# The last stage's first block computed inside attention's last unit instead of after it

## The chip, the core and the metric

The kernel runs on one core of a Trainium2 chip, in one launch. The metric is device time in microseconds (us); the time is the median of several runs of the same program. The core has five engines that run their own instruction lists and meet only at semaphores: PE (TensorE: matmuls, transposes), DVE (VectorE), ACT (ScalarE), POOL (GpSimd) and SP (SyncE, which here issues every DMA).

## The reference, cut to what matters

Two transformer-like layers over x of shape 4 x 2048 x 256 (float32):

```python
xn = _layernorm(x)
x = x + _L0_attn_ref(xn, ...) + _L0_ffn_ref(xn, ...)     # 16 heads of 16, softmax attention; gated feed-forward
xn = _layernorm(x)
x = x + _L1_attn_ref(xn, ...) + _L1_ffn_ref(xn, ...)     # 8 heads of 64, a scan over time; three merged matrices and tanh
```

In the first attention each output row is `softmax(q k) v` over 2048 keys, for 64 (batch, head) pairs, and then `out @ w_out.T + b_out`.

## The kernel before, in words

The program has three stages, separated by a barrier of all five engines (`end_phase`: each engine adds to `phase_done` and waits until all five have).

**Stage 1** normalises, projects and rotates q and k, and stores them and the residual to scratch memory in HBM. **Stage 2** is attention over 64 heads in 64 *units*; a unit is two heads by half of the 2048 queries. A unit walks 16 key tiles (`kt`), taken in pairs: per tile PE makes four score blocks (`scores`, L653) into a ring of three PSUM banks, ACT takes the exponential of each (`exponentials`, L864) and so frees its bank, and PE weighs the values with them (`weigh`, L666, issued in bursts two tiles later) into bank 7. PE also computes the scores of later units a second way, for row maxima (`max_scores`, L644) into banks 3 to 6, which DVE reduces; these run some tiles ahead, so in the second part of unit 62 and in the whole of unit 63 (the last) there are none, banks 3 to 6 are unused and DVE is free. At key tile 2 of the next unit ACT copies bank 7 out (`copy_output`, L792, tile `o_head`), and SP stores it to `scratch_o`: 16 rows of values and, as row 17, the softmax sums. The sums are not divided out in stage 2.

**Stage 3** works over 16 blocks of 512 tokens. For a block `c`, SP loads the attention values (`a_raw`), the reciprocals of the sums spread over partitions (`a_sum`) and the residual (`xc`); POOL multiplies (`attention_normal`, L1366), ACT rounds to a high part (`attention_hi`, L792, tile `a_hi`), POOL makes the low part (`attention_lo`, L1371); PE projects with the two parts (`project_out`, 24 matmuls, L581 on `w_hi_out`), DVE adds the residual and finds the norm (`residual`, `roots`), ACT normalises (`residual_normal`, L918, tile `xn`), PE transposes (`xn_transposes2`, 8, L555), ACT and DVE split the result (`evacuate_t2`, `norm_lo`), and PE starts the q projection (L581 on `xn_hi`). In a running step `c` the projection, norm and transposes of block c + 1 and the loads and normalising of block c + 2 are mixed in. The first block has nothing to be mixed into: its whole sequence stands between the barrier and step 0 ("the head").

The reciprocals take their own way, over HBM: SP gathers the sums (L489), DVE inverts them (L1147), SP writes them to `scratch_r` (L492), and `load_heads` reads them from there. The last two heads' sums exist only after unit 63; SP fetches them after the barrier (L524), DVE inverts them (L1234) and SP writes them (L527).

SP executes its list in order, so a wait in it holds every DMA behind it; the same is true of POOL and ACT. In steps 0 and 1 of stage 3 the orders that matter are: SP, the loads of block c + 2; POOL, `attention_normal(c+2)`, `output_lo(c-1)`, `attention_lo(c+2)`; ACT, the four q copies (L947), `output_hi(c-1)`, `attention_hi(c+2)`, the gate (L956), then `lg` (L959), the logits whose transposes PE issues next but one projection.

Of the kernel before, what the change touches and what calls it, by code (L numbers as in the profile page):

```python
# [7 lines left out]
F32R = mybir.dt.float32r  # L8
# [6 lines left out]
P = 128  # L15
B, S, D = 4, 2048, 256
# [22 lines left out]
def build(nc, a, out):  # L39
# [12 lines left out]
    with top:  # L52
# [6 lines left out]
        def allocator(stack):  # L59
# [65 lines left out]
        o2_lo, o2_hi = sb("o2_lo", [P, IT, CH]), sb("o2_hi", [P, IT, CH])  # L125
# [3 lines left out]
        xn2_lo = [sb(f"xn2_lo{p}", [P, DT, CH]) for p in range(2)]  # L129
        q2 = [sb(f"q2{p}", [P, IT, CH]) for p in range(2)]  # L130
# [10 lines left out]
        stats2 = [sb(f"stats2{i}", [P, TT, 6]) for i in range(2)]  # L141
        mv2 = sb("mv2", [P, 2, TT, 2])
        nt2 = sb("nt2", [P, 2, 2, TT])
# [17 lines left out]
        recip = wa[:, :, :, :].rearrange("p m k n -> p (m k n)")[:, 0:NG * S // P]  # L161
# [41 lines left out]
            sem("consts2_ready"), sem("sums_in"), sem("recip_ready"), sem("recip_out"))  # L203
# [64 lines left out]
        ring3 = Ring(ring1.used, lambda x, k: bank3[x[0]][x[2]], [("op", 0, 0), ("op", 0, 1), ("t", 0, 0), ("t", 0, 1)]  # L268
# [62 lines left out]
        def run_units(eng, unit):  # L331
            unit(0, 0)
            with eng.Fori(0, LOOP) as turn:
                for j in range(1, PERIOD + 1):
                    unit(turn, j)
            for j in (1, 2, 3):
                unit(LOOP, j)

# [42 lines left out]
        def _(sp):  # L381
# [90 lines left out]

            def unit(turn, j):
                if j > 0:
                    store_output(turn, j - 1)
# [9 lines left out]

            for j in range(3):
                sp.wait_ge(o_stored[j], 64 * (NU // 3) + OPEN_DMA)
            sp.wait_ge(weights_split, len(weight_shapes))
            sp.dma_start(recip[0:2 * NG - 4, :],  # L489
                         scratch_o[0:NG - 2, HD, :].rearrange("g (u q) -> g u q", u=2)).then_inc(sums_in, 16)  # L490
            sp.wait_ge(recip_ready, 1)
            sp.dma_start(scratch_r[0:NG - 2, :].rearrange("g (u q) -> g u q", u=2), recip[0:2 * NG - 4, :])\  # L492
                .then_inc(recip_out, 16)
# [4 lines left out]

            def load_x(turn, c):
                src = scratch_x[bass.ds(turn * S + c * CH, CH), :]  # L500
                sp.dma_start(xc[c % NC][:, :, :], src.rearrange("(t p) d -> p t d", p=P)).then_inc(x1_loaded[c % NC], 16)

            def load_heads(turn, c):
                for ct in range(DT):
                    g = (turn + c // NC) * H + ct * 8
                    cols = slice(c % NC * CH, (c % NC + 1) * CH)
                    sp.dma_start(a_raw[c % 2][:, ct, :], scratch_o[bass.ds(g, 8), 0:HD, cols]).then_inc(heads_loaded[c % 2], 16)
                    sp.dma_start(a_sum[c % 2][:, ct, :], scratch_r[bass.ds(g, 8), cols].unsqueeze(1)
                                 .to_broadcast([8, HD, CH])).then_inc(heads_loaded[c % 2], 16)
# [10 lines left out]
            for c in range(1, NC):  # L520
                load_x(0, c)

            last_row = scratch_r[NG - 2:NG, :].rearrange("g (p q) -> g p q", p=P // 2)
            sp.dma_start(last_sums[:, :], scratch_o[NG - 2:NG, HD, :].rearrange("g (p q) -> g p q", p=P // 2))\  # L524
                .then_inc(sums_in, 16)
            sp.wait_ge(recip_ready, 2)
            sp.dma_start(last_row, last_sums[:, :]).then_inc(recip_out, 16)  # L527
            sp.wait_ge(recip_out, 32)
# [928 lines left out]
```

## Time and profile before

| | |
|---|---|
| median of 3 runs | 3617.05 us (3614.4 to 3621.43) |
| the profiled execution, own time | 3625.76 us |
| its span, first to last instruction | 3623.7 us |
| PE busy, share of the span | 95% |
| DVE, ACT, POOL busy | 90%, 73%, 19% |
| mean granted TensorE clock | 0.971 |

The profile shows one execution. Busy shares are means over three stages with different limits; the stretch around the barrier between stages 2 and 3, at about 2990 to 3041 us, is what the change works on. PE busy is modelled from issue times, so a busy PE is not PE at its peak.

### The profile page before, as it was taken

The page shows a single profiled execution, that of the slowest core. Times are in us where ns is not written, and L with a number is a line of the kernel's source. Part 1 is how long each engine was busy: PE and PEld are TensorE (multiplying, and loading weights), DVE is VectorE, ACT ScalarE, POOL GpSimd, SP SyncE. Part 2 cuts the span into 40 slices and gives each one's busy share as a digit, 9 for nine tenths or more (in the row PEclk, how much of TensorE's full clock was granted, in tenths as well). Part 3 has the DMA queues.
Part 4 walks back from the last instruction along what each step waited for, and adds up shares of the span by engine and source line. Part 5 has one row for each costly group of instructions (what it writes and reads, how often), then busy time and mean ns, then how long its engine had stood idle before and what let it go on. Part 6 is the DMA issues. An engine that isn't in the chain of part 4 may idle for free.

```text
span 3623.7 us, 81863 instructions
## 1 busy us (share of the span) xinstructions
PE 3435.1 (95%) x29136; PEld 1792.5 (49%) x29136; DVE 3257.0 (90%) x6288; ACT 2628.3 (73%) x4874; POOL 671.2 (19%) x384
## 2 busy tenths in 40 slices
PE   7999699999999999999999999999999995999996
PEld 4665344444444444444444444444444444878785
DVE  7888499999999999999999999999999953778785
ACT  2233158888888888888887888888888893555553
POOL 6888410000000000000000000000000002455554
PEclk9999779999999999999999999999999997999998
DMA  4444501121111121111121111112111102112110
GB/s 142 133 133 126 130 14 24 23 40 25 23 24 24 23 37 27 24 23 24 23 34 28 26 23 24 23 24 36 29 23 23 24 13 75 42 65 69 50 59 24
DMA packets 91915, 159.12 MB, mean 44 GB/s; under 512 B 18568, under 2 KB 54664, under 8 KB 85120
## 3 DMA queue, kind: packets, MB, share of 16 engines
q1 hardware_dynamic: 91520, 153.86, 19.8%
q8 instruction: 247, 4.05, 0.5%
q14 instruction: 148, 1.21, 0.1%
HBM read 93.01 MB, written 60.82 MB: 42 GB/s over the span
## 4 chain that ended last, share of the span: by engine, by line
PE 73%; issue 7%; POOL 6%; DVE 4%; POOLq 3%; ACT 3%; DVEq 2%; DMA 1%; ACTq 0%; SPq 0%
PE psum L666 31%; PE psum L644 21%; PE psum L653 18%; POOLq L1314 3%; PE psum L581 2%; POOL r_cos L1315 1%; POOL x_in L1323 1%; POOL parts L1319 1%; POOL r_sin L1313 1%; DVE stats L1155 1%; DVE psum L1214 1%; POOL x_dif L1302 1%; ACT xn L918 1%; ACT z L918 1%; DVEq L1245 1%
## 5 line engine op out<-in xcount | busy, mean ns | idle before, releaser
L1091 DVE TENSOR_REDUCE max_part<-psum 128x1 f32<-128x512 f32 x4096 | 2469.4, 677 | 57.7 <-PE psum L644 57.6
L864 ACT ACTIVATE probs<-psum 128x512 f32<-128x512 f32 x4096 | 2155.2, 598 | 327.7 <-PE psum L653 322.8
L644 PE MATMUL psum<-k_stk,q_stk 48*128 48x512 f32 x4096 | 1495.5, 457 | 44.6 <-DMA k_stk<-scratch_k 32.1
L653 PE MATMUL psum<-q_stk,k_stk 50*128 50x512 f32 x4096 | 1460.7, 451 | 0.0
L666 PE MATMUL psum<-probs,v_head 128*32 128x340 f32 (+3 forms) x16384 | 1211.5, 391 | 0.1
L644 PEld LDWEIGHTS psum<-k_stk,q_stk 48*128 48x128 f32 x4096 | 659.8, 187 | 579.3 <-issue 428.0
L653 PEld LDWEIGHTS psum<-q_stk,k_stk 50*128 50x128 f32 x4096 | 651.2, 185 | 434.5 <-ACT probs L864 384.7
L666 PEld LDWEIGHTS psum<-probs,v_head 128*32 128x32 f32 x16384 | 377.4, 109 | 464.7 <-issue 442.7
L1351 POOL COPY v_head<-v_all 128x512 f32 (+1 forms) x32 | 19.6, 614 | 2346.0 <-ACT o_head L792 2346.0
L792 ACT ACTIVATE parts<-r_cos 128x512 fp32r<-128x512 f32 x64 | 40.1, 627 | 262.1 <-POOL r_cos L1315 262.1
L1040 DVE SCALAR_TENSOR_TENSOR x_mix<-x_dif,mu,xn_t 128x512 f32<-128x512 f32 x64 | 105.9, 1713 | 45.3 <-POOL x_dif L1302 39.2
L947 ACT ACTIVATE q<-psum,col 128x512 f32<-128x512 f32 x64 | 44.2, 690 | 132.2 <-PE psum L581 132.2
L562 PE MATMUL psum<-xn_t,w_qk 128*128 128x512 f32 x256 | 115.0, 602 | 4.4 <-DMA wf_v<-in_wf_v 4.4
L1366 POOL TENSOR_TENSOR a_raw<-a_raw,a_sum 128x1024 f32<-128x1024 f32 x16 | 38.4, 2398 | 308.3 <-DMA a_sum<-scratch_r 308.3
L1319 POOL TENSOR_TENSOR parts<-r_cos,parts 128x512 fp32r<-128x512 f32 x64 | 94.0, 1479 | 0.0
L1313 POOL TENSOR_TENSOR r_sin<-r_sin,sin_t 128x512 f32<-128x512 f32 x64 | 81.4, 1271 | 48.1 <-DVE r_sin L1059 48.1
L572 PE MATMUL psum<-wf_v,k_act 128*128 128x256 f32 x256 | 59.5, 385 | 31.2 <-ACT k_act L847 31.2
L581 PE MATMUL psum<-w_hi_o,o_hi 128*128 128x256 f32 x256 | 73.9, 289 | 15.6 <-POOL o_lo L1376 15.6
L1315 POOL TENSOR_TENSOR r_cos<-r_cos,r_sin 128x512 f32<-128x512 f32 x64 | 85.1, 1330 | 9.6 <-issue 0.9
L1376 POOL TENSOR_TENSOR o_lo<-o,o_hi 128x2048 fp32r<-128x2048 f32 x16 | 73.6, 4599 | 59.8 <-ACT o_hi L792 59.8
L562 PEld LDWEIGHTS psum<-xn_t,w_qk 128*128 128x128 f32 x256 | 49.4, 193 | 60.8 <-issue 60.0
L792 ACT ACTIVATE o_hi<-o 128x2048 fp32r<-128x2048 f32 x16 | 30.7, 1917 | 62.8 <-DVEq L1284 62.7
(150 smaller groups left out, 3295.3 us busy)
## 6 DMA issues: line engine op xcount, KB each, us to landing
q_stk<-scratch_q SPq DMA_DIRECT2D x192, 128.0 KB, 6.1
k_stk<-scratch_k SPq DMA_DIRECT2D x192, 128.0 KB, 7.9
scratch_q<-parts SPq DMA_DIRECT2D x32, 512.0 KB, 3.6
scratch_k<-parts SPq DMA_DIRECT2D x32, 512.0 KB, 3.8
scratch_o<-o_head SPq DMA_DIRECT2D x256, 34.0 KB
x_in<-in_x SPq DMA_DIRECT2D x16, 512.0 KB, 3.9
scratch_x<-x_in SPq DMA_DIRECT2D x16, 512.0 KB, 2.9
a_raw<-scratch_o SPq DMA_DIRECT2D x32, 256.0 KB
```

Source lines behind the costliest of these rows:

```text
L562: last = mm(dst, weights[:, kt, cols], moving[:, kt, offset:offset + CH], start=(kt == 0), stop=(kt == n_k - 1))
L581: last = mm(dst, stationary(i, k).bitcast(F32R), moving(m, k).bitcast(F32R), start=(n == 0), stop=(n == len(pairs) - 1))
L644: mm(psum[:, NST + n % NMX, :], q_stk[buffer(u)][rows, q0:q0 + P].bitcast(F32R), k_stk[buffer(u)][rows, k0:k0 + 512].bitcast(F32R), start= ...
L653: mm(psum[:, n % NST, :], k_stk[buffer(j)][rows, kt * P:(kt + 1) * P].bitcast(F32R), q_stk[buffer(j)][rows, q0:q0 + 512].bitcast(F32R), st ...
L666: last = mm(psum[32 * c:32 * c + 32, 7, q0:q1], v_head[buffer(j)][:, score_head(c), kt, :], probs[kt % NP][:, c * 512 + q0:c * 512 + q1], ...
L864: nc.scalar.activation(probs[kt % NP][:, c * 512:(c + 1) * 512], psum[:, n % NST, :], ACT.Exp, scale=HD ** -0.5).then_inc(st_free[n % NST], 1)
L1040: last = v.scalar_tensor_tensor(x_mix[p][:, which, ct, :], x_dif[:, ct, :], mu[:, which, ct:ct + 1], xn_t[p][:, ct, 0:CH], ALU.mult, ALU.add)
L1091: v.tensor_reduce(max_part[g_off % 3][:, row, chunk:chunk + 1], psum[:, NST + n % NMX, :], AX.X, ALU.max)\
L1313: g_.tensor_tensor(r_sin[j][:, :], r_sin[j][:, :], sin_t[:, c * CH:(c + 1) * CH], ALU.mult)
L1314: pool.drain()
L1315: g_.tensor_tensor(r_cos[j][:, :], r_cos[j][:, :], r_sin[j][:, :], ALU.add).then_inc(rot_ready, 1)
L1319: g_.tensor_tensor(parts[j][:, 1, :].bitcast(F32R), r_cos[j][:, :], parts[j][:, 0, :], ALU.subtract).then_inc(lo_ready, 1)
```

## The change

The head of stage 3 is taken out from behind the barrier and put into stage 2's units 62 and 63.

- SP, at the start of unit 62's part of its list (`load_nearly_all`): gathers the sums of the first 48 heads, loads `a_raw` for blocks 0 and 1 and `xc` for blocks 0 to 3. At the start of unit 63's part (`divide_nearly_all`): waits for DVE's reciprocals, writes them, waits for the write, loads `a_sum` for blocks 0 and 1.
- The sums are now inverted in three pieces: 48 heads, 14 heads (after unit 62's output is stored), and the last 2.
- ACT in unit 63: `attention_hi` of blocks 0 and 1 ahead of key tiles 6 and 8, `residual_normal(0)` ahead of key tile 14, `evacuate_t2(0)` after the last exponential.
- PE in unit 63: `first_projection` (the 24 matmuls of `project_out`) after the pair of key tiles 8 and 9, into banks 3 and 4; the 8 transposes ahead of the last three bursts, into banks 5 and 3.
- DVE and POOL do their parts of the head before the barrier; `roots` uses bank 6 there.
- The last two heads' sums (`divide_last`) move from ahead of step 0 to SP's list behind step 0's loads; DVE's reciprocal of them moves to the end of its step 0.
- Buffers that the head writes are allotted lower, in what stage 2 no longer reads (`v_all`).

```diff
+            def load_nearly_all():
+                sp.wait_ge(v_ready, NU // 2)
+                sp.wait_ge(weights_split, len(weight_shapes))
+                for j in range(3):
+                    sp.wait_ge(o_stored[j], 64 * (NEARLY // 3) + OPEN_DMA)
+                sp.dma_start(recip, scratch_o[0:NEARLY, HD, :].rearrange("g (u q) -> g u q", u=2)).then_inc(sums_in[0], 16)
+                load_raw(0, 0)
+                load_raw(0, 1)
+                for c in range(NC):
+                    load_x(0, c)
+            def divide_nearly_all():
+                sp.wait_ge(recip_ready[0], 1)
+                sp.dma_start(scratch_r[0:NEARLY, :].rearrange("g (u q) -> g u q", u=2), recip).then_inc(recip_out[0], 16)
+                sp.wait_ge(recip_out[0], 16)
+                load_sums(0, 0)
+                load_sums(0, 1)
             def unit(turn, j):
+                if is_last(turn, j + 1):
+                    load_nearly_all()
+                if is_last(turn, j):
+                    divide_nearly_all()
...
-            sp.wait_ge(recip_out, 16)
-            load_heads(0, 0)
-            load_x(0, 0)
-            load_heads(0, 1)
...
             def step(segment, turn, c):
                 if there(segment, c + 2):
                     sp.wait_ge(xn2_ready, turn * NC + (c + 1))
-                    load_heads(turn, c + 2)
+                    load_raw(turn, c + 2)
+                    load_sums(turn, c + 2)
+                if segment == "head" and c == 0:
+                    divide_last()
...
+            def first_projection():
...
+                project_out(Banks(pe, ring3, "head", 0), 0, 0)
...
+                    if is_last(turn, j) and kt == 8:
+                        first_projection()
             run_units(pe, unit)
+            xn_transposes2(Banks(pe, ring3, "head", 0), 0, 0)
...
+                    if is_last(turn, j) and kt in (6, 8):
+                        attention_hi(0, (kt - 6) // 2)
+                    if is_last(turn, j) and kt == 14:
+                        residual_normal(0, 0)
...
             run_units(act, unit)
+            evacuate_t2(Banks(act, ring3, "head", 0), 0)
             copy_output(LOOP, 3)
```

Three places in the order of the built programs.

ACT, from the output copy at key tile 2 of unit 63 to the gate of step 0; `probs` are the exponentials. Before:

```order
L792 ACTIVATE o_head<-psum 128x512
L864 ACTIVATE probs<-psum 128x512 x56
L792 ACTIVATE o_head<-psum 128x512
L792 ACTIVATE a_hi<-a_raw 128x1024
L918 ACTIVATE xn<-xc,nt 128x256 x4
L792 ACTIVATE xn_hi<-psum 128x512 x2
L792 ACTIVATE a_hi<-a_raw 128x1024
L947 ACTIVATE q<-psum,col 128x512 x4
L792 ACTIVATE a_hi<-a_raw 128x1024
L956 ACTIVATE gate<-q,half_aug 128x512 x4
```

Now:

```order
L831 ACTIVATE o_head<-psum 128x512
L903 ACTIVATE probs<-psum 128x512 x16
L831 ACTIVATE a_hi<-a_raw 128x1024
L903 ACTIVATE probs<-psum 128x512 x8
L831 ACTIVATE a_hi<-a_raw 128x1024
L903 ACTIVATE probs<-psum 128x512 x24
L924 ACTIVATE xn<-xc,nt 128x256 x4
L903 ACTIVATE probs<-psum 128x512 x8
L831 ACTIVATE xn_hi<-psum 128x512 x2
L831 ACTIVATE o_head<-psum 128x512
L985 ACTIVATE q<-psum,col 128x512 x4
L831 ACTIVATE a_hi<-a_raw 128x1024
```

Two `a_hi`, one `xn` group and the two `xn_hi` moved from behind the last output copy to between and behind the exponentials.

PE at the end of unit 63, from the last scores to the first q matmul, now (before, the transposes of `xn` and, ahead of them, the 24 matmuls on `w_hi_out` and `w_lo_out` stood behind the last weighing):

```order
L686 MATMUL psum<-q_stk,k_stk 128x512 x2
L699 MATMUL psum<-probs,v_head 32x342 x4
L588 MATMUL psum<-ident,xn 128x128 x8
L699 MATMUL psum<-probs,v_head 32x340 x4
L699 MATMUL psum<-probs,v_head 32x172 x4
L699 MATMUL psum<-probs,v_head 32x170 x4
L699 MATMUL psum<-probs,v_head 32x342 x4
L614 MATMUL psum<-xn_hi,w_hi_q 128x512
```

The q projection now stands directly behind the weighing, with only the barrier between them.

SP from the barrier on, with its waits; the last two heads' sums are `last_sums`, and the four DMAs of a block are two `a_raw` and two `a_sum`. Before, the sums and then the loads of blocks 2 and 3:

```order
L524 DMA last_sums<-scratch_o 128x1x32
L527 DMA scratch_r<-last_sums 128x32 [waits recip_ready]
L507 DMA a_raw<-scratch_o 128x1x512 [waits xn2_ready,recip_out]
L508 DMA a_sum<-scratch_r 128x1x512
L507 DMA a_raw<-scratch_o 128x1x512
L508 DMA a_sum<-scratch_r 128x1x512
L507 DMA a_raw<-scratch_o 128x1x512 [waits xn2_ready]
L508 DMA a_sum<-scratch_r 128x1x512
```

Now:

```order
L490 DMA a_raw<-scratch_o 128x1x512 [waits o_stored0,xn2_ready,phase_done]
L490 DMA a_raw<-scratch_o 128x1x512
L496 DMA a_sum<-scratch_r 128x1x512 x2
L553 DMA last_sums<-scratch_o 128x1x32
L556 DMA scratch_r<-last_sums 128x32 [waits recip_ready2]
L490 DMA a_raw<-scratch_o 128x1x512 [waits xn2_ready,recip_out2,recip_out1]
L490 DMA a_raw<-scratch_o 128x1x512
L496 DMA a_sum<-scratch_r 128x1x512 x2
```

The wait for the last reciprocals moved from ahead of block 2's loads to between block 2's and block 3's.

## Rows read from the trace of the kernel before

**Rows 1.** The page: busy time by engine; a DMA's size and us to landing.

```profile
PE 3435.1 (95%) x29136; PEld 1792.5 (49%) x29136; DVE 3257.0 (90%) x6288; ACT 2628.3 (73%) x4874; POOL 671.2 (19%) x384
...
scratch_x<-x_in SPq DMA_DIRECT2D x16, 512.0 KB, 2.9
```

**Rows 2.** Busy by stretch: stretch, length, engines, granted clock, DMA share, GB/s.

```profile
2953.00:2990.50 37.50, 37.37 (x350) 14.82 (x350) 6.55 (x1) 34.09 (x65) 0.00 (x0) 1.00 0.08 26
2990.50:2999.40 8.90, 0.00 (x0) 0.00 (x0) 0.00 (x0) 0.60 (x1) 0.00 (x0) 0.70 0.12 43
...
3033.20:3041.30 8.10, 8.09 (x24) 6.39 (x25) 0.35 (x1) 2.19 (x4) 2.37 (x1) 0.67 0.29 83
```

**Rows 3.** The chain that ended last, around the barrier: start, us, what.

```profile
2992.15 7.11 DMA scratch_o<-o_head
...
3001.43 8.53 DMA a_sum<-scratch_r
...
3016.28 5.39 PE psum L581 x24
...
3027.66 2.08 ACT xn L918 x4
...
3033.21 18.09 PE psum L581 x78
```

**Rows 4.** The same chain in unit 63: the first scores of three pairs.

```profile
2955.74 0.43 PE psum L653 x2
...
2960.52 0.43 PE psum L653 x2
...
2965.02 0.44 PE psum L653 x2
```

**Rows 5.** ACT in order of time, unit 63, key tile 2.

```profile
2957.18 0.60 ACT L792 ACTIVATE o_head<-psum 128x512 f32<-128x512 f32 x1
```

**Rows 6.** PE in order of time, step 0: first of 24, and what follows them.

```profile
3041.31 0.28 PE L581 MATMUL psum<-w_hi_out,a_hi 128*128 128x256 f32 x1
...
3044.14 0.39 PE L581 MATMUL psum<-xn_hi,w_hi_k 128*128 128x512 f32 x1
```

**Rows 7.** The chain in step 0: a projection after `lg`, four of eight transposes.

```profile
3052.29 1.59 PE psum L581 x6
...
3059.95 0.45 PE psum L555 x4
```

**Rows 8.** DVE in order of time, units 62 and 63.

```profile
2941.26 0.15 DVE L1144 TENSOR_TENSOR v_bias<-v_scale,col 128x4 f32<-128x4 f32 x1
2978.57 6.55 DVE L1147 RECIPROCAL wa<-wa 124x1024 f32<-124x1024 f32 x1 [37.16 <-DMA wa<-scratch_o]
```

**Rows 9.** Busy by stretch, while 62 heads' sums are loaded.

```profile
2967.00:2978.00 11.00, 11.00 (x100) 4.30 (x103) 0.00 (x0) 10.43 (x21) 0.00 (x0) 1.00 0.13 48
```

**Rows 10.** SP's DMA issues in order of time, head and step 0.

```profile
3033.62 0.36 SPq L527 DMA_DIRECT2D scratch_r<-last_sums  x1
3035.07 0.63 SPq L507 DMA_DIRECT2D a_raw<-scratch_o  x1
...
3057.56 0.60 SPq L507 DMA_DIRECT2D a_raw<-scratch_o  x1
```

**Rows 11.** DVE in order of time, end of step 0.

```profile
3073.65 1.28 DVE L1227 SCALAR_TENSOR_TENSOR o<-psum,gate 128x512 f32<-128x512 f32 x2
```

**Rows 12.** POOL in order of time, start of step 1.

```profile
3066.93 2.35 POOL L1366 TENSOR_TENSOR a_raw<-a_raw,a_sum 128x1024 f32<-128x1024 f32 x1 [0.49 <-DMA a_sum<-scratch_r]
```

**Rows 13.** ACT in order of time, step 1.

```profile
3077.51 1.04 ACT L792 ACTIVATE a_hi<-a_raw 128x1024 fp32r<-128x1024 f32 x1
3078.46 2.56 ACT L956 ACTIVATE gate<-q,half_aug 128x512 f32<-128x512 f32 x4
3085.75 0.60 ACT L959 ACTIVATE lg<-psum 128x512 f32<-128x512 f32 x1 [4.73 <-PE psum L767]
```

**Rows 14.** Busy by stretch, after PE waited 4.2 us in step 1.

```profile
3068.80:3072.60 3.80, 3.75 (x10) 2.93 (x11) 3.75 (x7) 0.69 (x1) 0.48 (x1) 0.56 0.00 0
```

More of the change, by code:

```diff
@@ L701, in _, with project_out, xn_transposes2 @@
             pe.wait_ge(w12_free, 2)
+            def project_out(banks, turn, c):
+                pe.wait_ge(at_ready, turn * NC + (c + 1))
+                for pair in range(2):
+                    by_token2(banks, ("op", c, pair), pair, (a_hi[c % 2], a_lo[c % 2]), "out", DT)
+            def xn_transposes2(banks, turn, c):
+                pe.wait_ge(xn2_ready, turn * NC + (c + 1))
+                for ct in range(DT):
+                    transposes(banks, ("t", c, ct), xn2, lambda src, t: src[:, t, ct * P:(ct + 1) * P])
+            def first_projection():
+                end = max_number(NU, 0, 0)
+                for n in range(end - NMX, end):
+                    pe.wait_ge(mx_free[n % NMX], n // NMX + (1 + OPEN))
+                pe.wait_ge(weights_split, len(weight_shapes))
+                project_out(Banks(pe, ring3, "head", 0), 0, 0)
             def unit(turn, j):
@@ L871, in copy_output, with attention_hi, evacuate_t2, normalise2 @@
                 copy(o_head[j % 3][:, :], psum[:, 7, :]).then_inc(po_free[j % 3], 1)
+            def attention_hi(turn, c):
+                act.wait_ge(at_full, turn * NC + (c + 1))
+                copy(a_hi[c % 2][:, :, :].bitcast(F32R), a_raw[c % 2][:, :, :]).then_inc(at_hi_ready, 1)
+            def evacuate_t2(banks, c):
+                for ct in range(DT):
+                    item = ("t", c, ct)
+                    copy(xn2_hi[c % 2][:, ct, :].bitcast(F32R), banks.arrived(item)).then_inc(xn2_hi_ready, 1)
+            def normalise2(dst, src, i):
+                for t in range(TT):
+                    last = nc.scalar.activation(dst[:, t, :], src[:, t, :], ACT.Identity,
+                                                bias=nt2[:, 1, i, t:t + 1], scale=nt2[:, 0, i, t:t + 1])
+                return last
+            def residual_normal(turn, c):
+                act.wait_ge(roots_ready, turn * NC + (c + 1))
+                normalise2(xn2, xc[c % NC], 0).then_inc(xn2_ready, 1)
             def unit(turn, j):
@@ L908, in output_hi @@
                 copy(o2_hi[:, :, :].bitcast(F32R), o2[:, :, :]).then_inc(o2_hi_ready, 1)
-            def evacuate_t2(banks, c):
-                for ct in range(DT):
-                    item = ("t", c, ct)
-                    copy(xn2_hi[c % 2][:, ct, :].bitcast(F32R), banks.arrived(item)).then_inc(xn2_hi_ready, 1)
-            def normalise2(dst, src, i):
-                for t in range(TT):
-                    last = nc.scalar.activation(dst[:, t, :], src[:, t, :], ACT.Identity,
-                                                bias=nt2[:, 1, i, t:t + 1], scale=nt2[:, 0, i, t:t + 1])
-                return last
-            def residual_normal(turn, c):
-                act.wait_ge(roots_ready, turn * NC + (c + 1))
-                normalise2(xn2, xc[c % NC], 0).then_inc(xn2_ready, 1)
             def output_normal(turn, c):
@@ L928, in output_normal @@
                 normalise2(z2, z2, 1).then_inc(z2_ready, 1)
-            attention_hi(0, 0)
-            residual_normal(0, 0)
-            evacuate_t2(banks, 0)
-            attention_hi(0, 1)
             def step(segment, turn, c):
@@ L1284, in step @@
                 dve.drain().then_inc(o2_full, 1)
+                if segment == "head" and c == 0:
+                    dve.wait_ge(sums_in[2], 16)
+                    v.reciprocal(last_sums[:, :], last_sums[:, :]).then_inc(recip_ready[2], 1)
             run_dense(dve, SEG3, step)
```

113 lines of the change are left out of this document (54 added, 59 removed).

## The prediction

> **What bounds the kernel now.** I read the page first: PE is busy 95% of the span and POOL 19% [rows 1]. That mean says nothing of the barrier, so I cut the span into stretches there. In the last attention unit PE is busy 37.37 of 37.5 us and ACT 34.09: both nearly full [rows 2]. Then PE does nothing for 8.9 us, and the granted clock falls to a mean of 0.70 over that stretch [rows 2].
>
> The chain of waits tells why [rows 3]: the last output's store lands at 2992.15 + 7.11 = 2999.26; only then do the loads start; the reciprocals land 8.53 us after their issue; POOL, ACT and POOL again prepare the block; PE's 24 matmuls take from 3016.28 to 3021.67, at the lower clock; DVE's norm and ACT's 2.08 us follow; and the q projection starts at 3033.21. From landing to q projection are 33.95 us in which only one block is worked on. This stretch, not PE's 95%, is what the change can win.
>
> **What is removed.** The barrier stays, and so does the store ahead of it, since SP still waits for the last output. Behind the barrier PE now finds its q operands ready. I allow 0.15 us from landing to the first matmul. Removed: 33.95 - 0.15 = 33.8 us. The q projection itself should not change: it runs 8.1 us at a mean clock of 0.67 [rows 2], having begun at the lower of the two levels (1.2 GHz), and after 8.9 us of idle PE it will begin there again.
>
> **What is added in unit 63.** The same work now stands between scores and exponentials. Pieces on engines with room (DVE, and POOL, at 19%) cost nothing as long as their results come in time; those on ACT and PE do not, as both are nearly full.
>
> How much of a piece on ACT is absorbed, one row group shows. The pair of key tiles with the output copy takes 2960.52 - 2955.74 = 4.78 us, the next pair 2965.02 - 2960.52 = 4.50 [rows 4]. The copy lasts 0.60 [rows 5] and costs 0.28, so 0.32 is absorbed. I take 0.32 off each piece:
>
> - `attention_hi(0)`, 1.04 us [rows 13]: 0.7.
> - `attention_hi(1)`: 0.7, and a wait. POOL runs low part 0, then product 1, 2.35 us each [rows 12], and can begin only when ACT's copy 0 ends. That is 4.7 us; between the two copies lie 8 exponentials, 4.5 us less what the ring catches up. With the handovers I take 0.5. Together 1.2.
> - `residual_normal`, 2.08 us [rows 3]: 1.8.
> - the 24 matmuls at the full level (2.4 GHz): 3044.14 - 3041.31 = 2.8 us [rows 6]. Three filled score banks can cover 3 x 0.56 = 1.7 of ACT's time, but PE itself is full, so I take all of it.
> - the 8 transposes: 2 x 0.45 = 0.9 [rows 7], in a stretch in which PE has nothing but weighing left, so all of it.
> - `evacuate_t2` on ACT, two copies of 0.6, lies beside PE's last weighing: nothing. If that cover failed, 1.2.
>
> Sum 0.7 + 1.2 + 1.8 + 2.8 + 0.9 = 7.4 us. Bounds: from below half of ACT's pieces (as the copy cost about half), 2.0, 1.1 for the matmuls if the banks cover the rest, and no transposes: 3.1. From above every piece in full, 1.0 + 1.5 + 2.1 + 2.8 + 0.9, and 2.6 for a late `a_sum` (next): 10.9.
>
> **Does `a_sum` come in time?** ACT wants product 0 ahead of key tile 6: after the copy at 2957.18 [rows 5] come 0.6 and 16 exponentials at 4.50 / 8, so at 2966.8. DVE is done with maxima and constants at 2941.41 and inverts for 6.55 us [rows 8], to 2948.0. SP then writes 384 KB and waits. The rows give two paces. A load of such rows moves 48 GB/s at a DMA share of 0.13, some two of 16 engines [rows 9], so 8.2 us; other DMAs of 512 KB into HBM land in 2.9 us [rows 1]. Four loads of a block need 3066.93 - 3057.56 = 9.4 us from first issue to POOL's start [rows 10, 12], and POOL 2.35. So product 0 is ready between 2948.0 + 0.3 + 2.9 + 9.4 + 2.4 = 2963.0 and 2968.3 plus some handovers, say 2969.4: 3.8 early to 2.6 late. I take no delay, as the first block's two loads are half of the four.
>
> A rule bears on which pace holds. In the rows the gathering of 62 heads uses some two engines [rows 9]. The Trainium skill, "DMA: Bandwidth & Descriptors", section "Why a DMA increments its semaphore by 16 and not by 1", says that such a DMA runs on the largest number of engines up to 16 that divides the slowest dimension of both sides. For 62 that is 2, which the row bears out; for 48 heads it would be 16. By the rule the write is fast and the delay 0; by the 48 GB/s row the sum would be up to 2.6 us worse.
>
> Where PE needs the low part, after tiles 8 and 9, POOL has made it about 4 us before. The norm chain behind the 24 matmuls was 6.0 us in the old head (3021.67 to 3027.66) [rows 3], against about 15 exponentials (8.4 us) until key tile 14: hidden. SP's early loads stand behind unit 62's shift values and ahead of unit 61's store, which DVE's maxima and PE do not wait for.
>
> **What is added in step 1.** Here lies the price that is easy to overlook. `divide_last` now stands in SP's list between the loads of blocks 2 and 3, and it waits for a reciprocal that DVE makes only at the end of its step 0. Behind it wait block 3's loads; behind those POOL's product 3; behind that ACT's `attention_hi(3)`; and behind that, in ACT's order, the gate and `lg`, which PE's transposes in step 1 need.
>
> In the times of the old trace: DVE ends step 0 at 3074.93 [rows 11]; drain, reciprocal and issue 0.5; write and wait 3035.07 - 3033.62 = 1.45 [rows 10]. So block 3's loads are issued at 3076.9 instead of 3057.56. With 9.4 to POOL's start and 2.35 for the product, ACT starts the copy at 3088.7 instead of 3077.51. The gate follows after 0.95 and takes 2.56 [rows 13]: `lg` starts at 3092.2 instead of 3085.75, 6.4 us later. PE has one projection of 1.59 us [rows 7] to do meanwhile, against 0.6 for `lg` and a handover, so 0.6 of slack are used up: 5.8 us. DVE's softmax waits for those transposes at once, so nothing in the step gives it back.
>
> And PE idles for those 5.8 us. After its wait of 4.2 us in step 1 the next 3.8 us ran at a mean clock of 0.56 [rows 14]; at half speed 3.4 us of work lose about 1.6. I add 1.6. Step 1 together: 7.4. Bounds: nothing, if something else were late there anyway; and 5.8 + 3 = 9 with a longer slow stretch.
>
> **The sum.** 33.8 - 7.4 - 7.4 = 19.0 us. The profiled execution takes 3625.76 us, 2.1 of it outside its span, and would take 3606.8. It was 8.7 us slower than the median of the runs, 3617.05; a sum of stretches near one barrier does not scale with that, so I take the 19 off the median: 3598. Bounds of this case: 33.8 - 10.9 - 9 = 14 and 33.8 - 3.1 - 4 = 27 (4 in step 1 if the clock costs nothing and PE's slack is 2.4 us), so 3590 to 3603.
>
> **The rivals.**
> - *The wait in step 1 is hidden.* If ACT and PE have more slack there than the rows show, the gain is 33.8 - 7.4 = 26.4: 3591. For it speaks that ACT idles 4.73 us ahead of `lg` [rows 13]; against it that this idle time is less than the delay of 11.2 us of the copy ahead of it.
> - *`a_sum` or the sums come late in unit 63.* Each us after 2966.8 is one of ACT's, and a PE wait of some us costs a slow stretch as well. At 6 us late and 3 for the clock: 33.8 - 7.4 - 9 - 7.4 = 10: 3607. Against it: even the slow pace is 2.6 late.
> - *Slower than before.* The same chain, far later: ACT stands in its list at `attention_hi(0)` and all exponentials behind it. It decides when the delay passes 19 us, so with product 0 after about 2986, 38 us after the reciprocal, where the rows give 15 to 21. Say 30 us late: 3617.05 + 11 = 3628.
> - *The change does not do what it says*: PE still waits behind the barrier, for `norm_lo`, which DVE does after the reciprocals of 14 more heads. Those need unit 62's output in HBM and a gathering. If that ended 25 us behind the exponentials, the gain would be gone: 3617. But it can be issued some 30 us ahead of the end, and one gathering fills a stretch of 11 [rows 9].
>
> **How the numbers follow.** Chances: forecast 0.58, hidden wait 0.20, late sums 0.12, no gain 0.05, slower 0.05. The time is the likeliest case's, 3598. The range covers the forecast, the hidden wait and most of the late sums, with the runs' own spread of some 3 us: 3587 to 3608. About 0.2%, 7.2 us, is what a measurement of this kernel can tell from no change; the first two cases and nearly all of the third are beyond it: faster 0.90, same 0.05, slower 0.05.
>
> **What the profile after would show.** Right: the q matmuls start within half a us of the barrier, some 7 us later than 2999.4; ACT shows no idle time ahead of `attention_hi(0)`, under 1 us ahead of `attention_hi(1)`; unit 63 is about 7 us longer; SP issues block 3's loads after a write of `last_sums` at the end of step 0; ACT waits for POOL ahead of the copy in step 1, and PE idles some 6 us ahead of the transposes of `lg`, with the clock at half behind it. Wrong: a wait of several us in unit 63 ahead of a copy or the 24 matmuls, or steps 0 and 1 as long as before.

## The result, and the profile after

| | before | changed |
|---|---|---|
| median, both kernels run on the same chip, 8 runs each | 3620.11 us (3614.4 to 3623.64) | 3602.62 us (3597.22 to 3609.42) |
| ratio to before, 95% interval | | 0.9954 (0.9943 to 0.9965) |
| the profiled execution: own time, span | 3625.76, 3623.7 us | 3607.64, 3605.6 us |

The medians differ by 17.5 us, where 19.0 were forecast; the ratio makes the kernel 0.46% faster. The measured 3602.62 lies inside the range of 3587 to 3608 and 4.6 us above the 3598 that was named: 1.5 us are the smaller gain, and 3.1 us are the median of before, 3620.11 here and 3617.05 in the forecast. The two profiled spans differ by 18.1 us. I follow those 18.1 us through the trace.

The busy shares of the page moved hardly at all, and tell as little of the change as before [rows 1]:

```profile
PE 3449.4 (96%) x29136; PEld 1803.4 (50%) x29136; DVE 3259.3 (90%) x6289; ACT 2626.4 (73%) x4874; POOL 671.7 (19%) x384
```

The chain that ended last, in the changed kernel, from unit 63 to step 1 (start, us, what):

```profile
2980.44 3.61 PE psum L614 x24
...
2999.70 1.90 PE psum L588 x8
...
3005.48 7.01 DMA scratch_o<-o_head
3012.57 17.16 PE psum L614 x78
...
3053.88 1.45 DMA scratch_r<-last_sums
...
3057.33 6.25 DMA a_sum<-scratch_r
...
3063.65 2.38 POOL a_raw L1406
```

**Behind the barrier.** The last store lands at 3005.48 + 7.01 = 3012.49 and the q projection starts at 3012.57, 0.08 us later. From the last output copy (3003.89) to that start are 8.68 us; before they were 42.63 (3033.21 - 2990.58). The difference is 33.95, where 33.8 were forecast. The output copy before:

```profile
2990.58 0.60 ACT L792 ACTIVATE o_head<-psum 128x512 f32<-128x512 f32 x1 [1.45 <-PE psum L666]
```

**In unit 63.** ACT in order of time (start, us, what, and in brackets its idle time ahead and who ended it):

```profile
2959.48 0.61 ACT L831 ACTIVATE o_head<-psum 128x512 f32<-128x512 f32 x1
...
2968.77 1.06 ACT L831 ACTIVATE a_hi<-a_raw 128x1024 fp32r<-128x1024 f32 x1
...
2974.63 1.06 ACT L831 ACTIVATE a_hi<-a_raw 128x1024 fp32r<-128x1024 f32 x1 [0.53 <-POOL a_raw L1406]
...
2984.56 3.04 ACT L903 ACTIVATE probs<-psum 128x512 f32<-128x512 f32 x6 [4.31 <-PE psum L686]
...
2993.36 2.06 ACT L924 ACTIVATE xn<-xc,nt 128x256 f32<-128x256 f32 x4
...
3003.89 0.60 ACT L831 ACTIVATE o_head<-psum 128x512 f32<-128x512 f32 x1 [1.66 <-PE psum L699]
```

From output copy to output copy the unit takes 3003.89 - 2959.48 = 44.41 us, against 33.41 before: +11.0, where 7.4 were forecast. The starts of the exponentials say where. Between the first exponentials of one pair of key tiles and of the next lie, for pairs 1 to 7, and from the start of the eighth to the copy:

| pair | 1 | 2 | 3 | 4 | 5 | 6 | 7 | last to copy |
|---|---|---|---|---|---|---|---|---|
| before, us | 4.75 | 4.53 | 4.51 | 4.51 | 4.51 | 4.51 | 4.51 | 5.85 |
| changed, us | 4.76 | 4.53 | 5.23 | 5.88 | 8.97 | 4.52 | 6.24 | 8.57 |
| what is new there | | | copy 0 | copy 1 | 24 matmuls | | norm | transposes |

The stretches (start:end, length, busy us and instructions of PE, weight load, DVE, ACT and POOL, granted clock, DMA share, GB/s) show what the two largest additions have in common; the last three are from stage 3:

```profile
2975.00:2978.30 3.30, 2.44 (x27) 0.97 (x19) 0.00 (x0) 3.30 (x7) 2.36 (x1) 1.00 0.02 5
2978.30:2981.70 3.40, 3.40 (x20) 1.82 (x17) 0.00 (x0) 1.39 (x3) 0.00 (x0) 0.50 0.00 0
2985.00:2998.70 13.70, 12.48 (x113) 4.94 (x109) 5.61 (x24) 12.88 (x27) 0.00 (x0) 1.00 0.04 10
2998.70:3002.20 3.50, 3.50 (x24) 1.87 (x20) 0.69 (x1) 2.16 (x4) 0.00 (x0) 0.51 0.00 0
...
3012.50:3015.80 3.30, 3.23 (x8) 2.56 (x9) 0.00 (x0) 0.18 (x1) 0.00 (x0) 0.50 0.27 66
3066.90:3070.10 3.20, 0.01 (x1) 0.00 (x0) 0.16 (x1) 3.15 (x6) 3.20 (x1) 1.00 0.00 0
3070.10:3073.90 3.80, 3.77 (x12) 2.81 (x12) 1.39 (x8) 3.32 (x7) 2.74 (x2) 0.55 0.01 2
```

Twice in unit 63 the granted clock stands at 0.50, the lower of the two levels (1.2 of 2.4 GHz), for 3.4 us each (a *fall* from here on): in the pair with the 24 matmuls, after a stretch in which PE was idle 0.86 of 3.3 us (behind copy 1), and in the transposes, after one in which it was idle 1.22 of 13.7 (behind the norm). Before, all of unit 63 ran at 1.00 [rows 2]. Copy 0, as long as copy 1, left PE idle for only 0.22 us, and no fall followed it; ahead of copy 1 ACT also waited 0.53 us for POOL.

**In step 1.** SP's DMA issues in order of time, then ACT's:

```profile
2950.40 0.33 SPq L513 DMA_DIRECT2D scratch_r<-wa  x1
2953.41 2.53 SPq L496 DMA_DIRECT2D a_sum<-scratch_r  x4
...
3012.65 1.28 SPq L490 DMA_DIRECT2D a_raw<-scratch_o  x2
...
3053.88 0.38 SPq L556 DMA_DIRECT2D scratch_r<-last_sums  x1
3055.38 1.27 SPq L490 DMA_DIRECT2D a_raw<-scratch_o  x2
```

```profile
3066.06 1.06 ACT L831 ACTIVATE a_hi<-a_raw 128x1024 fp32r<-128x1024 f32 x1 [8.81 <-POOL a_raw L1406]
3067.02 2.55 ACT L994 ACTIVATE gate<-q,half_aug 128x512 f32<-128x512 f32 x4
3069.47 0.57 ACT L997 ACTIVATE lg<-psum 128x512 f32<-128x512 f32 x1
```

Block 3's loads are issued at 3055.38, behind the write of the last sums; before they followed block 2's by some 22 us [rows 10]. ACT now waits 8.81 us for POOL ahead of the copy, and no longer ahead of `lg`, where it had 4.73 [rows 13]. PE waits 3.23 us ahead of the transposes of `lg`, and then the clock is at 0.50 for 3.4 us (3070.43 to 3073.84). From the transposes of `lg` in step 0 to those in step 1 are 37.99 us (33.39 before), to those in step 2 another 35.43 (33.54): +4.6 and +1.9. Since step 0 is 0.9 us shorter (from q's start to its transposes 19.58, before 20.51), the clean measure is from q's start to the transposes of step 2: 93.00 us for 87.44, +5.6, where 5.8 + 1.6 = 7.4 were forecast.

The two parts of that 7.4 can be told apart with experiment 1 below, which has the same stretches at the lower clock at the barrier and in step 1 (6.8 us each) and not the wait. Against it step 1 takes 3.5 us more and step 2, in which the 3.4 us at 0.50 lie, 1.8 more. So the wait cost 3.5 where 5.8 were forecast, and the clock behind it 1.8 where 1.6 were. `lg` starts 56.9 us after q (52.5 before), 4.4 later and not 6.4: the loads are issued 42.8 us after q instead of 43.7, and they take 8.3 us to POOL's start instead of 9.4.

**The account.** Unit 63 begins 2.3 us later (2957.18 became 2959.48; nothing is changed ahead of it but SP's loads, and among the later kernels of this study, alike up to there, that copy stands anywhere from 2949.6 to 2958.4). Unit 63 costs 11.0; the barrier gives 33.95; steps 0 to 2 cost 5.6; two steps of stage 3 where its loop turns take 36.8 instead of 38.5, -3.5; the rest is 0.4 in small differences. 2.3 + 11.0 - 33.95 + 5.6 - 3.5 + 0.4 = -18.15. The -3.5 is the clock again. In the trace of before each of these two steps ends with 3.4 us at 0.50 (from 3256.95 and from 3396.90), each behind a wait of PE of 2.0 us; in the changed kernel neither does. Of the 20 such steps in the ten traces of the changed kernel and its variants one ends so, in experiment 7, and it takes 38.56. No part of the change works in these steps. Whether chance or the new program keeps the clock up there is not shown, as before has a single trace.

### The profile page after: what moved, and what is told of

The parts are those of the page before. It is cut to its first block, busy times and chain, and to the rows that moved or that the text cites. A ratio compares the mean times of both kernels' runs of the same rounds, so it can differ in the third digit from the quotient of the medians.

```text
span 3605.6 us, 81836 instructions
## 1 busy us (share of the span) xinstructions
PE 3449.4 (96%) x29136; PEld 1803.4 (50%) x29136; DVE 3259.3 (90%) x6289; ACT 2626.4 (73%) x4874; POOL 671.7 (19%) x384
## 4 chain that ended last, share of the span: by engine, by line
PE 73%; issue 7%; POOL 6%; DVE 4%; ACT 3%; POOLq 3%; DVEq 2%; DMA 1%; ACTq 0%; SPq 0%
PE psum L699 31%; PE psum L677 21%; PE psum L686 18%; POOLq L1356 3%; PE psum L614 2%; POOL r_cos L1357 1%; POOL x_in L1365 1%; POOL parts L1361 1%; POOL r_sin L1355 1%; POOL x_dif L1344 1%; DVE psum L1251 1%; DVE stats L1192 1%; ACT xn L924 1%; ACT z L924 1%; DVEq L1190 1%
## 5 line engine op out<-in xcount | busy, mean ns | idle before, releaser
L605 PE MATMUL psum<-wf_v,k_act 128*128 128x256 f32 x256 | 67.9, 425 | 22.8 <-ACT k_act L886 22.8
L1217 DVE TENSOR_TENSOR xc<-psum,xc 128x512 f32<-128x512 f32 x32 | 20.9, 687 | 64.4 <-PE psum L614 54.9
```

## The experiments

The theory after the result: the price in step 1 is that of the place of `divide_last` in SP's list; the extra price in unit 63 is the clock, which falls after short idle times of PE that long ACT pieces cause. The rival: the pieces themselves cost more than their rows say. All kernels are edits of the changed kernel; each ratio is to the kernel before, run on the same chip. The median of before was 3620.11 us beside the changed kernel, 3618.49 beside 1, 2, 3 and 5, 3621.07 beside 4, 6, 7 and 8, and 3618.22 beside 9.

| kernel | median us | ratio (95%) | unit 63 | copy to q | step 1 / 2 | lower clock in unit 63, us |
|---|---|---|---|---|---|---|
| before | 3620.11 | 1 | 33.41 | 42.63 | 33.39 / 33.54 | 0 |
| changed | 3602.62 | 0.9954 (0.9943, 0.9965) | 44.41 | 8.68 | 37.99 / 35.43 | 3.4 + 3.4 |
| 1 sums after loads | 3597.43 | 0.9931 (0.9917, 0.9945) | 46.95 | 8.70 | 34.52 / 33.61 | 6.8 + 6.8 |
| 2 second copy late | 3603.24 | 0.9948 (0.9934, 0.9962) | 43.11 | 8.68 | 38.27 / 35.25 | 6.8 |
| 3 transposes last | 3604.37 | 0.9952 (0.9938, 0.9965) | 41.79 | 8.68 | 38.11 / 35.46 | 3.4 |
| 4 barrier without store | 3594.63 | 0.9935 (0.9922, 0.9948) | 44.41 | 2.22 | 38.73 / 35.05 | 3.4 + 3.4 |
| 5 loads only | 3616.87 | 0.9991 (0.9977, 1.0005) | 42.75 | 25.07 | 37.99 / 35.69 | 20.5 |
| 6 short pieces | 3600.66 | 0.9944 (0.9931, 0.9957) | 39.45 | 8.66 | 37.89 / 35.75 | 0 |
| 7 loads only, short pieces | 3610.9 | 0.9972 (0.9962, 0.9983) | 33.94 | 25.82 | 38.14 / 35.99 | 0 |
| 8 all three | 3584.96 | 0.9899 (0.9885, 0.9914) | 39.45 | 0.69 | 35.12 / 33.61 | 0 |
| 9 all, block 2 early | 3583.65 | 0.9896 (0.988, 0.9913) | 39.44 | 0.68 | 34.48 / 33.62 | 0 |

Unit 63 is measured from output copy to output copy, a step between the transposes of `lg`. Both, and the clock, are from one trace of each kernel. The intervals of 1, 2, 3, 4 and 6 overlap that of the changed kernel, so a gain of one of these edits is read from its trace; 8 and 9 are clear of it.

**1. The last sums behind block 3's loads.**

```diff
-                if segment == "head" and c == 0:
+                if segment == "head" and c == 1:
                     divide_last()
```

> One edit to the changed kernel: SP divides the last two heads' sums behind block 3's loads, not between block 2's and block 3's. Theory (the wait for DVE's reciprocal holds block 3's loads, and so lg in step 1): block 3's loads are issued some 24 us after the first q matmul, as before the change, in place of 42.8; from the lg transposes of step 0 to those of step 1 it is 33.4 us again (before the change 33.39, changed kernel 37.99), and to step 2's 33.5 (33.54 and 35.43). Time 3603 - 6.5 = 3596. Rival (step 1 is longer for another reason, such as the clock behind the barrier or the new order of the loads): 38.0 and 35.4 stay, and the time is 3603.

SP's issues, and ACT's, of this kernel in steps 0 and 1:

```profile
3032.76 1.24 SPq L490 DMA_DIRECT2D a_raw<-scratch_o  x2
...
3035.32 0.54 SPq L553 DMA_DIRECT2D last_sums<-scratch_o  x1
3050.66 0.38 SPq L556 DMA_DIRECT2D scratch_r<-last_sums  x1
```

```profile
3053.86 1.04 ACT L831 ACTIVATE a_hi<-a_raw 128x1024 fp32r<-128x1024 f32 x1
3054.80 2.56 ACT L994 ACTIVATE gate<-q,half_aug 128x512 f32<-128x512 f32 x4
3062.08 0.60 ACT L997 ACTIVATE lg<-psum 128x512 f32<-128x512 f32 x1 [4.72 <-PE psum L806]
```

Block 3's loads are issued ahead of the sums, the copy waits for nothing, and `lg` again waits 4.72 us for its projection, as before [rows 13]. From q's start to the transposes of step 2 are 87.56 us: 5.4 of the 5.6 us are gone (step 0 is 1.1 us shorter than before and step 1 1.1 longer; the stretch at 0.50 lasts 2.9 us from q's start instead of 5.3, and 6.8 in step 1 instead of 3.4). The median is 5.2 us below the changed kernel's, though in the profiled execution unit 63 was 2.5 us longer (both falls of the clock lasted 6.8 us). The price in step 1 was the place in SP's list.

**2. The second copy behind the exponentials.** `attention_hi(0, 1)` leaves key tile 8 and follows `evacuate_t2`:

```diff
-                    if is_last(turn, j) and kt in (6, 8):
-                        attention_hi(0, (kt - 6) // 2)
+                    if is_last(turn, j) and kt == 6:
+                        attention_hi(0, 0)
...
             evacuate_t2(Banks(act, ring3, "head", 0), 0)
+            attention_hi(0, 1)
```

> One edit to the changed kernel: ACT's rounding copy for block 1 stands behind the last exponentials, not ahead of key tile 8. Theory (ACT's wait for POOL and the copy left PE without scores to make, the granted clock fell, and the 24 matmuls and the tiles around them ran at the lower level): the pair of tiles 6 and 7 takes 4.5 us (changed kernel 5.88), no stretch at the lower clock at the 24 matmuls, the pair of tiles 8 and 9 with them takes 4.5 + 2.8 = 7.3 (changed kernel 8.97); unit 63 from copy to copy 41.4 in place of 44.4; time 3600. Rival (the 24 matmuls bring the low clock with them, or the ring alone does): 4.5 for the first pair, but 9.0 stays for the second; unit 63 43.0; time 3601.5.

The pair with the 24 matmuls, and the stretch in the last one:

```profile
2972.70:2980.30 7.60, 7.60 (x65) 4.69 (x65) 1.19 (x2) 4.26 (x9) 0.41 (x1) 1.00 0.01 2
2992.80:2999.60 6.80, 6.80 (x43) 3.08 (x47) 1.07 (x2) 3.95 (x8) 0.00 (x0) 0.50 0.00 0
```

Without copy 1 PE has no idle time ahead of the matmuls, the clock stays at 1.00, and the two pairs take 4.52 and 7.54, 2.8 us less than the 14.85 of the changed kernel. So the matmuls alone cost 3.0 at the full level. But the fall behind the norm lasted 6.8 us here instead of 3.4, and the last part took 10.05 instead of 8.57 (in experiment 1, where it also lasted 6.8 us but copy 1 was not there, 9.61). Unit 63 is 1.3 us shorter, and the time is no better than the changed kernel's.

**3. The transposes behind the last weighing.** `xn_transposes2` follows the three bursts, and `evacuate_t2` the output copy.

```diff
             run_units(pe, unit)
-            xn_transposes2(Banks(pe, ring3, "head", 0), 0, 0)
             for third in range(3):
                 burst(LOOP, 3, KT - 2, third)
+            xn_transposes2(Banks(pe, ring3, "head", 0), 0, 0)
...
+            copy_output(LOOP, 3)
             evacuate_t2(Banks(act, ring3, "head", 0), 0)
-            copy_output(LOOP, 3)
```

> One edit to the changed kernel: PE transposes the norm behind the last weighing, and ACT copies the last output out ahead of the two high parts. Theory (the barrier is set by the last output's store, so what stands ahead of that store costs and what stands behind it costs nothing): from the start of the last pair of tiles to the last output copy 5.9 to 6.2 us in place of 8.57, as before the change (5.85); store, barrier and q follow by the same 8.7; time 3603 - 2.5 = 3600.5. Rival (the transposes were hidden, and the last pair is longer for the clock alone): 7.7 to 8.6, time 3602 to 3603.

```profile
2974.50:2982.00 7.50, 6.87 (x56) 4.49 (x56) 1.16 (x2) 4.10 (x9) 2.36 (x1) 1.00 0.00 0
...
2995.40:2998.80 3.40, 3.40 (x30) 1.27 (x26) 0.00 (x0) 1.48 (x3) 0.00 (x0) 0.50 0.00 0
```

The last part takes 7.39 instead of 8.57, with a fall of 3.4 us in both: the transposes' place costs 1.2 us (at the lower clock, where the eight take 1.90). The rest of the surplus (7.39 against 5.85, 1.5 us) we put down to the fall, which came though no transpose stood there; 3.4 us at half speed in a PE shown busy would lose 1.7 at most. No trace has the norm in one piece without a fall, so the 1.5 is argued and not shown. Of copy 1 this run shows something else: PE idled as in the changed kernel, the pair took 5.88 as there, but the clock did not fall, and the pair with the matmuls took 7.52. The same idle time is not always followed by a fall. The time tells nothing: its interval covers that of the changed kernel.

**4. The barrier without the store.** SP goes to the barrier as soon as the last store is issued; those that need it landed, `divide_last` and DVE's first write into its buffer's place, wait for it themselves.

```diff
             store_output(LOOP, 3)
-            sp.wait_ge(o_stored[0], 64 * (NU // 3 + 1) + OPEN_DMA)
             end_phase(sp, 2)
...
             def divide_last():
+                sp.wait_ge(o_stored[0], 64 * (NU // 3 + 1) + OPEN_DMA)
...
+                if segment == "head" and c == 0:
+                    dve.wait_ge(o_stored[0], 64 * (NU // 3 + 1) + OPEN_DMA)
```

> One edit to the changed kernel: SP comes to the barrier behind the issue of the last output's store, not behind its landing; SP waits for the landing ahead of the last two heads' sums, and DVE ahead of step 0's first feed-forward sums. Theory (what is left between the stages is that landing alone): from ACT's last output copy to the first q matmul about 2.2 us (0.6 copy, 1.3 issues, 0.3) in place of 8.68; PE idles some 2 us, not 8.8, so the slow start of the q projection shrinks by about 1; time 3603 - 7.5 = 3595.5. Rival (q waits there for its operands, the low parts from DVE): 8 to 9 us stay; 3603.

PE at the barrier (start, us, what, idle time ahead):

```profile
2996.21 0.50 PE L614 MATMUL psum<-xn_hi,w_hi_q 128*128 128x512 f32 x1 [2.36 <-SPq L321]
```

From copy to q are 2.22 us instead of 8.68, and the median is 8.0 below the changed kernel's. Unit 63 is 44.41 as in the changed kernel: its two falls came again. What the change left behind the barrier, 6.5 us, was the landing of a store that step 0 does not need.

**5. The loads alone.** The 24 matmuls, the norm and the transposes go back behind the barrier; the loads, products and ACT's copies stay in unit 63.

```diff
-                    if is_last(turn, j) and kt == 8:
-                        first_projection()
...
-            xn_transposes2(Banks(pe, ring3, "head", 0), 0, 0)
...
             pe.wait_ge(consts2_ready, 1)
+            first_projection()
+            xn_transposes2(banks, 0, 0)
...
-                    if is_last(turn, j) and kt == 14:
-                        residual_normal(0, 0)
...
```

> One part of the change alone: loads, sums, products and the two rounding copies stay in units 62 and 63; the 24 matmuls, the norm and the transposes stand behind the barrier again. Theory (both parts gain what they free behind the barrier less what they add to unit 63): unit 63 has only the copies' 2.1 us more than before the change, 35.5 from copy to copy; behind the barrier the 24 matmuls start at once and the q matmuls follow 17 us later, as before the change (3016.28 to 3033.21); against the changed kernel +17 - 8.9 = +8; time 3611. Rival (unit 63 is so full that the moved matmuls and norm cost there what they save): 3603.

```profile
2968.00:2971.70 3.70, 2.85 (x21) 0.93 (x13) 0.00 (x0) 3.18 (x7) 2.53 (x2) 1.00 0.12 35
2971.70:2992.20 20.50, 20.50 (x121) 6.70 (x120) 0.00 (x0) 12.70 (x25) 1.06 (x1) 0.50 0.00 1
```

The miss that taught most: no matmul is added in unit 63, and still it takes 42.75 us. PE idled 0.86 us behind copy 1, the clock fell, and it stayed at 0.50 for 20.5 us in which PE is shown busy throughout. Pairs took 6.54, 6.91 and 6.91 us instead of 4.51. The 12 runs lie between 3605 and 3628 us. How long the lower clock held in the other executions only profiles of them could show.

**6. The same work in short pieces.** Copy 0 in two halves ahead of key tiles 5 and 6, copy 1 behind the exponentials, the norm in four pieces of one 128-token tile between the exponentials of key tiles 13 and 14:

```diff
-                    if is_last(turn, j) and kt in (6, 8):
-                        attention_hi(0, (kt - 6) // 2)
-                    if is_last(turn, j) and kt == 14:
-                        residual_normal(0, 0)
+                    if is_last(turn, j) and kt in (5, 6):
+                        attention_hi_half(kt - 5)
                     for c in range(4):
+                        if is_last(turn, j) and kt in (13, 14) and c in (1, 3):
+                            normal_piece(2 * (kt - 13) + c // 2)
                         exponentials(turn, j, kt, c)
...
             evacuate_t2(Banks(act, ring3, "head", 0), 0)
+            attention_hi(0, 1)
```

> The changed kernel with ACT's pieces in unit 63 cut short: the first rounding copy in two halves ahead of key tiles 5 and 6, the norm in four pieces between single exponentials of key tiles 13 and 14, the second rounding copy behind the last exponentials. Theory (each long ACT piece leaves PE without free score banks for about a us, and after such a gap the granted clock may fall): PE has no gap over 0.5 us in unit 63 and no stretch at the lower clock there; pairs with pieces take 4.5 plus 0.3 to 0.6, the pair with the 24 matmuls 7.5, the last 6.8; copy to copy 39 in place of 44.4; time 3603 - 5 = 3598. Rival (the 24 matmuls or the ring bring the lower clock in some executions whatever ACT does): a slow stretch of 3.4 us or more somewhere in the unit, 41 to 44, time 3600 to 3603.

Unit 63 in three stretches:

```profile
2953.70:2968.30 14.60, 14.52 (x123) 5.72 (x121) 0.00 (x0) 13.83 (x28) 6.68 (x3) 1.00 0.14 47
2968.30:2975.80 7.50, 7.50 (x65) 4.66 (x65) 1.13 (x2) 4.24 (x8) 0.38 (x1) 1.00 0.01 2
2975.80:2993.20 17.40, 16.77 (x158) 7.21 (x157) 7.30 (x27) 16.15 (x32) 0.32 (x1) 1.00 0.03 8
```

The clock is at 1.00 in all three, and PE has no idle time over 0.47 us. The unit is 5.0 us shorter with the same work on every engine. Its pairs are 5.04, 4.54, 7.53, 4.52, 4.99 and 7.82. Each of the six traces with copy 1 or the norm in one piece between the exponentials has a fall, behind an idle time of PE of 0.85 us or more; the four with short pieces (6 to 9) have neither. So the idle time that such a piece causes brings the fall. Not all of the 5.0 us is the clock: two falls of 3.4 us at half speed lose 3.4 at most, and the rest is that the pieces themselves now delay less. The median gained 2.0 us, less than the trace's 5.0 (expected 3598); the intervals overlap, so the size of the gain in time is not settled by this run.

**7. The loads alone, in short pieces.** Experiment 5 with copy 0 in halves and copy 1 behind the exponentials.

> The loads, sums, products and rounding copies alone in units 62 and 63 as in the earlier run of that part, the rest behind the barrier, but the first rounding copy in two halves and the second behind the last exponentials. Theory (that run lost some 7 us to the lower clock, which fell after the second copy's wait and stayed low for 20.5 us): no slow stretch in unit 63, 34.2 us from copy to copy (42.75 there, 33.41 before the change), and 3616.9 - 8 = 3609, with less spread between runs than the 22 us seen there. Rival (the clock falls for another reason): 38 to 43 us, 3613 to 3617.

```profile
2956.80:2990.70 33.90, 33.70 (x312) 13.51 (x310) 1.75 (x1) 31.69 (x61) 7.49 (x4) 1.00 0.08 25
```

Unit 63 takes 33.94 us, 8.8 less than in 5 and within 0.6 of before, at 1.00 throughout. The only difference to 5 is how ACT's two copies are cut and placed; they were worth 6.0 us in the medians, whose intervals just overlap. Copy 0 caused no fall anywhere, so it is copy 1's place that counts. The run also splits the gain: against before on the same chip (3621.07) the loads alone give 10.2 us; the compute part gives another 10.2 (3610.9 against 3600.66), where the traces have 17.2 less behind the barrier and 5.5 more in unit 63.

**8 and 9. The edits together.** Experiments 1, 4 and 6 in one, with the last store issued, and POOL's low part of block 1 made, behind the barrier; and then also block 2's loads ahead of the barrier. SP's list in 9, against the changed kernel:

```diff
+            sp.wait_ge(xn2_ready, 1)
+            load_raw(0, 2)
+            load_sums(0, 2)
+            end_phase(sp, 2)
             store_output(LOOP, 3)
-            sp.wait_ge(o_stored[0], 64 * (NU // 3 + 1) + OPEN_DMA)
-            end_phase(sp, 2)
...
```

> The changed kernel with three edits together: the last sums behind block 3's loads, the short pieces, and the barrier without the store (its issue and POOL's low part of block 1 stand behind the barrier too). If they are independent: -5.3 as measured alone, -5 and -7.5 to -9 as expected, so 3603 - 18.5 = 3584.5; copy to q under 1.5 us, unit 63 39 us, 34 us from step 0's lg transposes to step 1's. If the barrier or the clock takes back part: 3588 to 3593.

> The three edits together, and one more: SP loads block 2 ahead of the barrier instead of behind it. Theory (with the barrier short, block 2's loads are what step 0 waits for, by the same path as block 3's in step 1: ACT's copy waits for POOL, lg for ACT, PE's transposes for lg): PE's gap of 2.2 us ahead of the lg transposes of step 0 goes, and the stretch at the lower clock behind it; first q matmul to those transposes 17.5 in place of 20.5, step 1 34.5 or less; time 3585 - 3 = 3582. Rival (step 0 waits for DVE or for ACT's own work there): 20 us stay, 3585.

In 8, the stretch ahead of the first transposes of `lg`, and the chain there:

```profile
3013.00:3015.80 2.80, 0.60 (x4) 0.17 (x2) 0.58 (x4) 2.71 (x5) 2.22 (x1) 1.00 0.00 0
```

```profile
3009.28 2.41 POOL a_raw L1422
...
3011.71 1.06 ACT a_hi L831
3012.77 2.98 ACTq L1012
```

In 9, the same place (chain):

```profile
2997.31 15.70 PE psum L617 x78
...
3014.00 1.59 PE psum L617 x6
3015.59 0.44 PE psum L591 x4
```

The three gains of 1, 4 and 6 add up, as far as medians that each carry several us of spread can show it: 3602.62 - 5.2 - 8.0 - 2.0 = 3587.4, and 8 takes 3584.96. With the barrier early, block 2's loads are the next thing late: PE idles 2.2 us in that stretch, for the same reason as in step 1, a copy of ACT's that waits for POOL ahead of the gate and `lg`. In 9 the chain is PE alone. From q to the first transposes are 18.12 us instead of 20.48, yet the medians of 8 and 9 cannot be told apart. Kernel 9 has the lowest median of the study, 1.04% below before and some 19 us below the changed kernel.

## Why the prediction came out as it did

**What it had right, by its own steps.** The bound was the stretch behind the barrier, and nearly all of it went: 33.95 us for 33.8. `a_sum` came in time. DVE and SP in units 62 and 63 are covered: SP writes the reciprocals at 2950.40 and issues `a_sum` at 2953.41, 3.0 us for a write and its wait, the short of the two paces; the stretch and POOL's first product:

```profile
2950.40:2953.40 3.00, 3.00 (x30) 1.18 (x28) 0.00 (x0) 2.85 (x7) 0.00 (x0) 1.00 0.45 131
```

```profile
2959.49 2.37 POOL L1406 TENSOR_TENSOR a_raw<-a_raw,a_sum 128x1024 f32<-128x1024 f32 x1 [113.45 <-DMA a_sum<-scratch_r]
```

The product is done at 2961.86, ACT takes it at 2968.77: 6.9 us early. The DMA share was 0.45 during the write, more than two of 16 engines could reach (0.125), where the gathering of 62 heads stood at 0.13 [rows 9]. The rule of the Trainium skill that the prediction weighed there, "DMA: Bandwidth & Descriptors", section "Why a DMA increments its semaphore by 16 and not by 1", has 48 heads on 16 engines and 62 on two; the trace agrees as far as these shares go.

With that the rival of late sums falls, and with it the slower case. The rival that PE would still wait for `norm_lo` falls too: DVE in order of time has the reciprocals of the 14 heads done at 2991.65 and begins `norm_lo` at 3001.41, 11 us ahead of q:

```profile
2989.91 1.74 DVE L1271 RECIPROCAL wa<-wa 112x256 f32<-112x256 f32 x1
3001.41 0.69 DVE L1235 TENSOR_TENSOR xn_lo<-psum,xn_hi 128x512 fp32r<-128x512 f32 x1 [9.76 <-ACT xn_hi L831]
```

The price in step 1 came by the route foretold, from SP's list over POOL and ACT to `lg`, then the clock: 5.6 for 7.4. The path was right and the wait too large: PE idled 3.23 us where some 6 were foretold, and the wait cost 3.5 us for 5.8; the loads took 3063.65 - 3055.38 = 8.3 us to POOL's start instead of 9.4. The rival that this wait is hidden falls by the trace and by experiment 1.

**What it had wrong.** The term that was mis-sized is what is added in unit 63, "Sum 0.7 + 1.2 + 1.8 + 2.8 + 0.9 = 7.4 us": it measured 11.0, just beyond its upper bound of 10.9. Piece by piece (from the pairs above): copy 0 0.7 for 0.7, copy 1 with its wait 1.4 for 1.2, the norm 1.7 for 1.8, the matmuls 4.5 for 2.8, the transposes 2.7 for 0.9. The 3.5 us are in the last two. Where the clock stayed up, the matmuls took 3.0 (experiments 2, 3 and 6), so 1.5 of their 1.7 too many are the clock. Of the transposes' 2.7 experiment 3 gives 1.2 to their place; the other 1.5 came with a fall and no transpose, and are the clock as far as is known. About 3 of the 3.5 us are thus the clock, half of it shown and half argued, for which the prediction had a term in step 1 and none in unit 63: in unit 63 it named a slow stretch only in the rival of late sums, and its upper bound held no more than every piece in full and a late `a_sum`.

The Trainium skill, "TensorE: Matmul & The Clock Gate", section "A second HAM failure mode: psum-queue depth-cycling", tells of a kernel whose PE idles briefly and often between groups of matmuls, and whose clock swings between its two levels for it. The traces here agree that short idle times are enough, and here even single ones were: in nine of ten cases an idle time of 0.85 to 1.22 us in a full PE was followed by 3.4 to 20.5 us at 0.50.

**What no step had.** Two things outside the sum: the start of unit 63 (+2.3), which varies between the traces, and the clock at the loop turns of stage 3 (-3.5), whose cause is open. So the total is closer than its terms: 3.6 us more than forecast in unit 63, against 1.8 less in steps 0 to 2 and 1.2 less from these two. That they nearly cancel is luck.

## What to carry to other kernels

When work moves into a stage where PE is full, price each piece on another engine by the longest idle time that it causes on PE, and look at the granted clock behind it; here cutting two pieces to about the length of one exponential, and moving the third behind the exponentials, took the falls away. In a list that is executed in order, place a wait behind everything that does not need it: one moved line gave back 5.4 us in the trace here. After a barrier has been emptied, look at what still holds it: here it was a store that nobody needed yet, worth another 6.5 us in the trace.

## What the runs showed of the hardware that was not expected

The clock after a short idle time of PE is not fixed. In unit 63 an idle time of 0.85 to 0.87 us behind copy 1 was followed by the lower level in four traces (the changed kernel, 1, 4 and 5) and not in 3; one of 1.22 us behind the norm in five of five (the changed kernel, 1, 2, 3 and 4); with 0.47 at most (6, 8, 9, and 7 with less) it never fell. It stayed low for 3.4 us (changed, 3, 4), 6.8 (1, 2) or 20.5 (5). What sets the length is open.

At the lower level the price depends on what PE does: the pair with the 24 matmuls took 7.5 us without a fall, 8.97 with 3.4 us of it and 10.46 with 6.8, some 0.43 us for each us. In experiment 5 pairs without the matmuls lost 2.4 of 6.9 us, about a third.
